# A graph network and slice attention on one core: a factor moved out of the relu, one-hot picks, the bias as a gathered row, and a three-pass middle product

## The diff under test

- A tile's sum is no longer multiplied by `dinv[i]` in the middle layers. It is relu(sum + b / dinv) * dinv, with `dinv * cinv` applied at the eviction of the product (`out_scale`), now by ScalarE. `1 / dinv` is kept in a second table in device memory, `root_rows`.
- `pick` is a plain one-hot matrix there. Its last row (slot 127) holds `1 / dinv` of the tile's nodes, loaded by SyncE, and row 127 of each gathered buffer holds the bias, so the matmul with `pick` adds the bias. A tile now has 127 slots for others.
- The last layer has the factor `dinv` in its picks (from a broadcast load of `dinv` for four tiles at a time) and the bias in slot 127 with 1.0; its bias matmul is gone.
- The middle product uses a high and a low part of each operand in float32r, in three passes (`split_product`, which was there before). ScalarE makes the high part with the relu, VectorE the low part.
- Own rows get eight buffers and picks sixteen in the middle layers; own rows are loaded eleven tiles ahead, and the loops are unrolled sixteen times. The last layer's SyncE and VectorE loops are unrolled eight times.
- In the flagged case the own rows are read from the general sums, by a branch on SyncE; the gathers have no branch any more.

The diff, cut to its core:

```diff
@@ weights
-                    (gb_sb[:], spread(gb[LAYERS - 1], [[1, D]])),
...
-                        for l in range(LAYERS):
-                            sp.dma_start(gbT[:, l, :], gb[l].rearrange("(f p) -> p f", p=P)).then_inc(loaded, 16)
...
+                    later = gw_sb[:, 1:LAYERS, :, :]
+                    ch.link(nc.vector.tensor_copy(gw_parts[0][:], later))
+                    ch.link(nc.vector.tensor_tensor(gw_parts[1][:], later, gw_parts[0][:], ALU.subtract))
@@ factors
-                        V.tensor_tensor(dinv[:], raised[:], cinv[:], ALU.mult).then_inc(masked, 1)
-                        for k, (lo, w) in enumerate(CH):
-                            dve.wait_ge(turned, k + 1)
-                            V.tensor_copy(by_tile[0:w, k, :], ps_t[0:w, :]).then_inc(copied, 1)
+                        chain.link(V.tensor_tensor(root_of[:], dinv[:], raised[:], ALU.mult))
+                        V.tensor_copy(dinv[:], raised[:]).then_inc(masked, 1)
+                        for i in range(2):
+                            for k, (lo, w) in enumerate(CH):
+                                dve.wait_ge(turned, i * len(CH) + k + 1)
+                                V.tensor_copy(by_tile[i][0:w, k, :], ps_t[0:w, :]).then_inc(copied, 1)
...
+                    ch.link(V.tensor_tensor(out_scale[:], cinv[:], dinv[:], ALU.mult))
@@ graph_layer
-    B, G = BUFFERS, AHEAD
+    B, G, O, K = BUFFERS, AHEAD, 8, 16
...
+                for i in range(G):
+                    sp.dma_start(others[i][P - 1:P, :], k["b"].rearrange("(a n) -> a n", a=1)).then_inc(bias_in, 16)
+
+                def load_roots(t):
+                    if t.at % ROWS == 0:
+                        b, m = t.slot(K), ROWS if t.g is not None else min(ROWS, NT - t.at)
+                        if t.reused(K):
+                            wait_apart(sp, sums, t.plus(ROWS - K).n, c.passed)
+                        sp.dma_start(pick[P - 1:P, b:b + m, :].rearrange("a k n -> a (k n)"),
+                                     roots[:, bass.ds(t.n * P, m * P)]).then_inc(root_in[b // ROWS], 16)
...
-                for t in steps(sp, -8, NT, 2 * NEAR, end=NT, ahead=8, buffers=2 * NEAR):
-                    at(t, 6, load_own)
-                    at(t, 0, store_y)
-                    if find:
-                        at(t, 8, load_near)
+                    for t in steps(sp, -14, NT, K, end=NT, ahead=14, buffers=K):
+                        at(t, 14, load_roots)
+                        at(t, 11, load_own)
+                        at(t, 0, store_y)
...
-                pool.wait_ge(cleared, G)
+                pool.wait_ge(bias_in, 16 * G)
...
-                    pe.wait_ge(relu_done, t.n + 1)
+                    pe.wait_ge(low_done, t.n + 1)
...
-                        last = nc.tensor.matmul(ps_out[b], hT[:, q, f * P:(f + 1) * P], k["w"][:, f, :],
-                                                start=(f == 0), stop=(f == FC - 1))
+                        last = split_product(nc, ps_out[b], [part[:, q, f * P:(f + 1) * P] for part in hT],
+                                             [part[:, f, :] for part in k["w_parts"]], f == 0, f == FC - 1)
...
+                    V.tensor_scalar(pick[0:P - 1, b, :], iota[0:P - 1, :P], k["slot_node"][0:P - 1, bass.ds(t.n, 1)],
+                                    None, ALU.is_equal).then_inc(picks, 1)
...
+                    V.scalar_tensor_tensor(hT[1][:, q, :], ps_sum[q], 0.0, hT[0][:, q, :], ALU.max,
+                                           ALU.subtract).then_inc(low_done, 1)
+                for t in steps(dve, -4, NT, K, end=NT, ahead=4, buffers=K):
+                    at(t, 4, pick_others)
+                    at(t, 4, scale_own)
+                    at(t, 2, low_part)
...
-                    for f in range(FC):
-                        part = slice(f * P, (f + 1) * P)
-                        last = nc.scalar.activation(hT[:, q, part], ps_sum[q][:, part], ACT.Relu,
-                                                    bias=k["bT"][:, f:f + 1])
-                    last.then_inc(relu_done, 1)
+                    nc.scalar.activation(hT[0][:, q, :], ps_sum[q], ACT.Relu).then_inc(high_done, 1)
...
+                    nc.scalar.activation(y[:, q, :], ps_out[b], ACT.Copy,
+                                         scale=k["out_scale"][:, bass.ds(t.n, 1)]).then_inc(y_done, 1)
@@ last_layer
+                        sp.dma_start(near[:, b, 0:m * P],
+                                     factors[bass.ds(t.n * P, m * P)].partition_broadcast(P)).then_inc(near_in[b], 16)
...
-                for t in steps(sp, -7, NT + 1, B, end=NT, behind=1, ahead=7):
+                    for t in steps(sp, -9, NT + 1, 2 * NEAR, end=NT, behind=1, ahead=9, buffers=2 * NEAR):
...
-                    nc.tensor.matmul(ps_sum[b], k["bias_pick"][:], k["gb_parts"][:], start=True, stop=False)
                     pe.wait_ge(picks, t.n + 1)
                     pe.wait_ge(others_in[o], t.uses(G) * 16 + 16)
-                    nc.tensor.matmul(ps_sum[b], pick[:, q, :], others[o][:], start=False, stop=True).then_inc(sums, 1)
+                    nc.tensor.matmul(ps_sum[b], pick[:, q, :], others[o][:], start=True, stop=True).then_inc(sums, 1)
```

More of the change, by code:

```diff
@@ L227, in gnn_ffn @@
         gw_sb = sb("gw_sb", [P, LAYERS, FC, D])
[L229 to L232, removed]
+        gw_parts = [sb(f"gw_{part}", [P, LAYERS - 1, FC, D], FP32R) for part in ("high", "low")]
         wfx_sb = sb("wfx_sb", [P, FC, INNER])
@@ L690, in _ @@
                     ch.link(V.tensor_reduce(most[:], counts[:], AX.X, ALU.max))
-                    ch.link(V.tensor_scalar(over[:], most[:], float(P), None, ALU.is_gt))
+                    ch.link(V.tensor_scalar(over[:], most[:], float(P - 1), None, ALU.is_gt))
                     ch.link(V.tensor_tensor(over[:], over[:], bad[:, 0:1], ALU.max))
@@ L728, in _ @@
                     ch.link(V.tensor_tensor(deg[:], deg[:], selfs[:], ALU.add))
+                    ch.link(V.tensor_scalar(selfs[:], selfs[:], over[:], None, ALU.add))
         with Phase(nc) as c:
@@ L747, in gnn_ffn @@
             mask = sb("mask", [P, NT], c=c)
-            by_tile = sb("by_tile", [P, -(-NT // P), P], c=c)
+            by_tile = [sb(f"by_tile{i}", [P, -(-NT // P), P], c=c) for i in range(2)]
+            root_of = sb("root_of", [P, NT], c=c)
             ps_sum = ps("ps_sum", [P, NT], c=c)
@@ L969, in gnn_ffn @@
                     NT=NT, D=D, FC=FC, table=tables[l], after=tables[l + 1], ident=ident, iota=iota,
-                    slot_row=slot_row, slot_node=slot_node, slot_dinv=slot_dinv, own_scale=own_scale, cinv=cinv,
-                    dinv_dram=dinv_dram, w=gw_sb[:, l + 1, :, :], bT=gbT[:, l, :], node_sums=node_sums, overflow_i=overflow_i), sb, ps, sem)
+                    slot_row=slot_row, slot_node=slot_node, selfs=selfs, out_scale=out_scale, b=gb[l],
+                    root_dram=root_dram, w_parts=[part[:, l, :, :] for part in gw_parts], node_sums=node_sums,
+                    overflow_i=overflow_i), sb, ps, sem)
             else:
@@ L1284, in graph_layer @@
     NT, D, FC, ident, iota = (k[n] for n in ("NT", "D", "FC", "ident", "iota"))
-    B, G = BUFFERS, AHEAD
+    B, G, O, K = BUFFERS, AHEAD, 8, 16
     with Phase(nc) as c:
-        own = sb("own", [P, B, D], c=c)
+        own = sb("own", [P, O, D], c=c)
         scaled_own = sb("scaled_own", [P, B, D], c=c)
@@ L1290, in graph_layer @@
         row = sb("row", [P, RING], I32, c)
-        pick = sb("pick", [P, B, P], c=c)
-        hT = sb("hT", [P, B, D], c=c)
+        pick = sb("pick", [P, K, P], c=c)
+        hT = [sb(f"hT_{part}", [P, B, D], FP32R, c) for part in ("high", "low")]
         y = sb("y", [P, B, D], c=c)
@@ L1297, in graph_layer @@
         cleared = sem("cleared", c)
-        own_in = [sem(f"own_in{i}", c) for i in range(B)]
+        bias_in = sem("bias_in", c)
+        own_in = [sem(f"own_in{i}", c) for i in range(O)]
+        root_in = [sem(f"root_in{i}", c) for i in range(K // ROWS)]
         others_in = [sem(f"others_in{i}", c) for i in range(G)]
@@ L1303, in graph_layer @@
         sums = sem("sums_done", c)
-        relu_done = sem("relu_done", c)
+        high_done = sem("high_done", c)
+        low_done = sem("low_done", c)
         outs_done = sem("outs_done", c)
@@ L1316, in _ @@
             def _(sp):
+                over = flagged(sp, k["overflow_i"])
+                roots = k["root_dram"].rearrange("n a -> a n")
                 sp.wait_ge(cleared, G)
[L1318 to L1332, removed]
+                for i in range(G):
[7 more added lines that the diff above has]
+                                     roots[:, bass.ds(t.n * P, m * P)]).then_inc(root_in[b // ROWS], 16)
                 def store_y(t):
@@ L1337, in store_y, with program, load_own @@
                     sp.dma_start(tile_rows(k["after"], t), y[:, b, :]).then_inc(y_out[b], 16)
-                for t in steps(sp, -8, NT, 2 * NEAR, end=NT, ahead=8, buffers=2 * NEAR):
```

(128 more changed lines are left out.)

99 lines of the change are left out of this document (42 added, 57 removed).

## The program it belongs to

```python
def gcn_norm(row, col, n):
    deg  = segment_sum(ones, row);     dinv = where(deg > 0, deg ** -0.5, 0)
    cdeg = segment_sum(dinv[row], col); cinv = where(cdeg > 0, cdeg ** -0.5, 0)
    return dinv[row] * cinv[col]
def gcn_conv(x, W, b, row, col, val, n):
    h = x @ W
    return segment_sum(val[:, None] * h[col], row) + b
# graph part: x = layernorm(input); edge_index = stack([src, dst]), dst has a self edge per node
for W, b in ((W0, b0), (W1, b1), (W2, b2)):
    x = relu(gcn_conv(x, W, b, row, col, val, n))
x2 = input + x
# slice attention over layernorm(x2): softmax of logits per head (8 heads of 64) gives w,
# tokens = w^T @ x per head, attention between the tokens, spread back with w, output projection
out = x2 + spread_back(...)
```

## Where the time went without the edit

| what | value |
|---|---|
| median of 3 runs | 4967.52 us (4966.58 to 4968.48) |
| the profiled execution, and the span of its profile | 4964.3 us, 4962.6 us |
| TensorE matmuls busy in the span | 4517.4 us (91%) |
| VectorE, ScalarE, GpSimd busy | 3609.0 us (73%), 2293.1 us (46%), 2135.3 us (43%) |
| DMA | 875.89 MB, mean 176 GB/s |
| first and last start of the two middle layers' sums (L1385) | 1296.6 us, 2586.4 us |

### One profiled run, no edit

How to read it: one execution, slowest core, us unless ns; L and a number is a source line. 1 busy time by engine, 2 the same in 40 slices (tenths; PEclk the granted TensorE clock), 3 DMA queues, 4 the chain that set the end, 5 groups by cost and what they waited for, 6 DMA issues and landing times. The chain is left out here.

```text
span 4962.6 us, 123706 instructions
## 1 busy us (share of the span) xinstructions
PE 4517.4 (91%) x26001; PEld 3664.5 (74%) x26001; DVE 3609.0 (73%) x10962; ACT 2293.1 (46%) x9585; POOL 2135.3 (43%) x3277
## 2 busy tenths in 40 slices
PE   1796665999899998999989999999999998999999
PEld 1332222888787877888877888888888886899999
DVE  5998445777466665666658888888888886677777
ACT  0000000666433333344337888888888885233333
POOL 0564665322466665766654444444444441000000
PEclk9998999999999999999999999999999998999999
DMA  1000001777677876777765555655656553788888
GB/s 27 0 0 2 0 0 39 250 242 243 185 233 234 233 230 195 212 211 209 209 186 167 182 183 181 183 181 182 182 182 183 181 182 99 251 284 284 282 285 266
DMA packets 796090, 875.89 MB, mean 176 GB/s; under 512 B 111128, under 2 KB 663857, under 8 KB 796036
## 3 DMA queue, kind: packets, MB, share of 16 engines
q1 hardware_dynamic: 680436, 746.75, 47.7%
q0 software_dynamic: 63984, 77.31, 6.9%
q10 hardware_dynamic: 51616, 51.26, 3.1%
HBM read 592.72 MB, written 358.90 MB: 192 GB/s over the span
## 5 line engine op out<-in xcount | busy, mean ns | idle before, releaser
L1361 POOL DMA_INDIRECT others<-features,row x782 | 790.7, 1011 | 431.4 <-issue 164.2
L1758 ACT ACTIVATE ex<-ps_log,nmx 128x64 f32<-128x64 f32 x3128 | 931.6, 324 | 26.6 <-DVE nmx L1700 1.1
L1453 ACT ACTIVATE hT<-ps_sum,gbT 128x128 f32<-128x128 f32 x1564 | 488.6, 363 | 816.9 <-PE ps_sum L1385 805.0
L1395 PE MATMUL ps_out<-gw_sb,hT 128*128 128x256 f32 x3128 | 805.1, 380 | 0.0
L1631 PE MATMUL ps_tok<-xn,w 128*128 128x256 f32 x3128 | 739.0, 379 | 0.6 <-DVE w L1713 0.6
L1758 ACT ACTIVATION_READ_ACCUMULATOR ex<-ps_log,nmx 128x1 f32 x3128 | 678.4, 217 | 0.0
L1436 DVE TENSOR_SCALAR y<-ps_out,cinv 128x256 f32<-128x256 f32 x782 | 378.1, 483 | 400.5 <-PE ps_out L1395 398.0
L1631 PEld LDWEIGHTS ps_tok<-xn,w 128*128 128x128 f32 x3128 | 593.9, 190 | 82.0 <-DVE w L1713 1.3
L1385 PE MATMUL ps_sum<-pick,others 128*128 128x128 f32 x3128 | 569.2, 277 | 2.9 <-DMA others<-features,row 2.9
L1395 PEld LDWEIGHTS ps_out<-gw_sb,hT 128*128 128x128 f32 x3128 | 535.6, 191 | 40.8 <-issue 0.4
L1581 POOL DMA_INDIRECT others<-features,row x391 | 427.5, 1093 | 176.6 <-POOL row L145 86.9
(11 more groups left out here) (312 smaller groups left out, 9453.7 us busy)
## 6 DMA issues: line engine op xcount, KB each, us to landing
own<-features SPq DMA_DIRECT2D x1173, 128.0 KB
features<-y SPq DMA_DIRECT2D x782, 128.0 KB
slice_weights<-w SPq DMA_DIRECT2D x391, 256.0 KB
o_w<-slice_weights SPq DMA_DIRECT2D x195, 512.0 KB
x_rows<-y SPq DMA_DIRECT2D x391, 128.0 KB
xres<-in_x SPq DMA_DIRECT2D x390, 128.0 KB
o_x<-x_rows SPq DMA_DIRECT2D x195, 256.0 KB
out<-o_o SPq DMA_DIRECT2D x195, 256.0 KB
```

The lines of the kernel that those rows point to most:

```text
L1361: nc.gpsimd.indirect_dma_start(out=others[b][:], out_offset=None, in_=source[0:NT * P, :], in_offset=bass.IndirectOffsetOnAxis(ap=row[:, r ...
L1395: last = nc.tensor.matmul(ps_out[b], hT[:, q, f * P:(f + 1) * P], k["w"][:, f, :], start=(f == 0), stop=(f == FC - 1))
L1453: last = nc.scalar.activation(hT[:, q, part], ps_sum[q][:, part], ACT.Relu, bias=k["bT"][:, f:f + 1])
L1758: nc.scalar.activation(ex[:, b, part], ps_log[b][:, part], ACT.Exp, bias=nmx[:, b, h:h + 1], accum_out=tot[:, b, h:h + 1]).then_inc(exp_do ...
```

## Expected

It took load waits to bound the first middle layer, TensorE the second and last, with GpSimd's 1.50 us a tile next in the middle layers; 66 + 15 + 59 - 10 = 130 us saved gives 4838 us, range 4765 to 4920.

## Measured

Change in run time: -1.9%.

The changed kernel takes 4875.73 us (median; 4872.59 to 4877.51), the kernel before 4967.05 us on the same chips: a ratio of 0.9812 (95% interval 0.9800 to 0.9824), 91 us less. The forecast was 4838 us, 130 less, with 4765 to 4920 us as the range.

What follows compares the result with a forecast made beforehand.

Steps and rivals of the forecast that it cites:

- the first middle layer waited for loads, and would gain 66 us: First middle layer: deeper buffers and the single-partition factor load remove load waits, 1.70 to 1.53 us a tile, 66 us.
- the load of factors to one partition: First middle layer: single-partition load of factors, credited together with deeper buffers for removing load waits, 66 us in all.
- the second middle layer would gain 15 us: Second middle layer: cheaper product, its gain cut by GpSimd's unchanged 1.50 us a tile; 1.53 expected, saving 15 us.
- TensorE would need 1.45 us a tile: Middle layers: six single-pass matmuls at 0.72 to 0.79 us replace four records at about 0.87, from 1.57 us a tile.
- the two engines' new work: Middle layers: VectorE swaps eviction for the low part, ScalarE gains the eviction; both under 1.2 us a tile, off the path.
- The feared chain from sum over ScalarE and VectorE to the product: Middle layers: strongest way to slower; products wait 0.3 us, 1.75 us a tile, ending near 5,060 us; slower overall 0.07.
- the last layer's bias matmul would give 0.15 us a tile, 59 us: Last layer: dropping the bias matmul saves 0.11 to 0.20 us a tile, say 0.15 over 391 tiles, 59 us.
- start-up would cost 10 us: Start of each layer: bias rows loaded before the first gather, splitting weights and the second factor table cost some 10 us.

## Looking back

### Why the prediction was right about the direction and the range, and wrong about the last layer

The main cause of the 91 us, and the largest single part of them: the first middle layer no longer waits for late own rows. With own rows in eight buffers and loaded eleven tiles ahead, and nothing else of the change, the kernel before went from 4967 to 4926 us, and its first middle layer from 663.1 to 619.1 us. The last layer gave 15 us, the three-pass product 3 and 6 in the two middle layers, the rest of the change 16 and 14 there, and about 7 are lost again where the layers start. The two savings on TensorE that the forecast priced, a cheaper middle product and one matmul less in the last layer, were mostly not paid out, because other engines kept the pace.

**That the first middle layer waited for loads, and would gain 66 us.** Right: 63.6 us. The wait of the scaled own rows on their load is in the waits of 300 us of that layer before, and not in those of 250 us after. These are the lines from before (who waited for whom: us in total, times, longest):

```profile
PE ps_sum L1381 <- DVE scaled_own L1428: 19.6, 30, 1.4
DVE scaled_own L1428 <- DMA own<-features: 18.9, 31, 1.6
```

Of the 63.6 us, 44 are the own rows alone, more buffers and earlier loads together. The forecast had named, beside them, the load of factors to one partition in place of the broadcast to all; dropping the broadcast was not needed for those 44, as its transfers were still there in that run.

**That the second middle layer would gain 15 us, since GpSimd's pace cuts what TensorE saves.** The number was right, 19.8 us, and so was the limit: GpSimd's four gathers and one row copy start over every 6.00 us, 1.50 us a tile. With the row copy made for eight tiles instead of four, an edit that makes neither the matmuls nor the transfers smaller, both middle layers fell from 599.5 and 594.2 to 557.0 and 553.1 us. Behind that pace the three-pass product is worth little: the changed kernel with the full float32 product has layers of 602.7 and 600.5 us. The same exchange with GpSimd at 1.40 us a tile is worth 44 and 46 us. A forecast from TensorE's column alone, 1.57 less 1.38 us a tile, would have promised 74 us in the second layer.

The source of the gain was not what the forecast said, and that the number came out is in part luck. It took TensorE's 1.57 us a tile before as work, because the engine was busy in 299 of 300 us, and let the cheaper product bring it down. The product gave 6 of the 19.8 us; the other 14 came with the float32 product in place. A tile before took TensorE 1.53 us where it did not wait: its product of one tile starts at 2301.45 us, that of the next at 2302.98,

```profile
2302.98 1.03 PE L1395 MATMUL ps_out<-gw_sb,hT 128*128 128x256 f32 x4
```

and its weight loads waited 10.1 us in 300 for ScalarE's relu, a wait that is gone after the change.

The Trainium skill, "Perfetto Trace Analysis", section "DMA Instruction — SWDGE (GPSIMD)", says that the record of such a DMA ends when its descriptors are generated and not when the data have moved. The trace agrees: before the change, the first gather of the second middle layer is recorded from 1971.38 to 1972.41 us, and the matmul on its rows starts at 1974.42 us, 2.0 us behind the record's end. So the 1.50 us a tile is the pace at which GpSimd issues the gathers, not the time in which a gather lands.

**That TensorE would need 1.45 us a tile.** Too high: 1.38 us, of which the product is 0.80, a trifle above the estimate of 0.72 to 0.79. The sum started from 1.57 us, of which only 1.53 was TensorE's work. From 1.53 the product itself saves 0.06 us (0.86 to 0.80), and the sum ahead of it 0.09: its last pair of float32 records takes 0.14 us from start to start ahead of the three-pass product and 0.23 ahead of the float32 one. It had no consequence, as GpSimd's 1.50 lay above both.

**That the two engines' new work would stay off the path.** Right: VectorE is busy 180 of 300 us and ScalarE 169 in the second middle layer, and the waits of TensorE there end at gathered rows, not at the low part. The feared chain from sum over ScalarE and VectorE to the product cost nothing that the trace shows.

**That the last layer's bias matmul would give 0.15 us a tile, 59 us.** This is the step that failed, and it is most of the distance from 130 to 91 us. The layer gave 14.7 us. With the bias matmul left out of the kernel before and nothing put in its place, the layer was shorter by 8.5 us and the kernel by 16. The matmul's own time was sized rightly. That TensorE was the limit before was also near the truth. A stretch of 300 us of the last layer, and one tile of it, before the change (first line: stretch, busy time and instructions of TensorE, its weight loads, VectorE, ScalarE and GpSimd, granted clock, DMA share, GB/s; then the turn of the normalised tile, 0.23 us behind the last product and so without a wait):

```profile
3400.00:3700.00 300.00, 300.00 (x1441) 245.79 (x1439) 262.73 (x757) 252.71 (x1363) 142.85 (x247) 1.00 0.60 182
...
3506.92 0.40 PE L1172 MATMUL ps_log<-wlog_high,xnT_low 128*128 128x512 f32 x1
3507.15 0.42 PE L1612 MATMUL ps_pair<-ident,xn 128*128 128x128 f32 x2
...
3507.96 1.89 PE L1631 MATMUL ps_tok<-xn,w 128*128 128x256 f32 x8
```

From the turn to the tokens that is 0.81 us; without the bias matmul and without a wait it is 0.66 us (3500.64 to 3501.30 in the changed kernel), or 0.65 in other tiles, so the matmul cost 0.15 to 0.17 us a tile. TensorE's own work without it is 3.79 us (below), so before it was 3.94 to 3.96 us, of the 3.97 that a tile took. What the forecast left out is what stands right behind: a loop through other engines of about 3.9 us a tile, so that only 0.04 us of the saving was paid.

ScalarE takes the tiles in this order: copy of the turned tile t+1, eight exponentials of tile t, normalisation of t+2. TensorE can turn t+2 only then, and ScalarE's next copy waits for that turn. ScalarE's timeline in the changed kernel:

```profile
3501.57 0.32 ACT L1778 ACTIVATE ex<-ps_log,nmx 128x64 f32<-128x64 f32 x1
...
3503.89 0.64 ACT L1768 ACTIVATE xn<-y,shift,rstd 128x255 f32<-128x255 f32 x1
3505.06 0.38 ACT L1761 ACTIVATE xnT_high<-ps_pair 128x256 fp32r<-128x256 f32 x1 [0.53 <-PE ps_pair L1629]
...
3509.36 0.32 ACT L1778 ACTIVATE ex<-ps_log,nmx 128x64 f32<-128x64 f32 x1
```

and TensorE's beside it, where the turn starts 0.41 us behind the last product instead of 0.23:

```profile
3504.18 0.40 PE L1174 MATMUL ps_log<-wlog_high,xnT_low 128*128 128x512 f32 x1
3504.59 0.44 PE L1629 MATMUL ps_pair<-ident,xn 128*128 128x128 f32 x2
```

After the turn come the sum, the tokens and the logits of t+2 on TensorE, their maximum on VectorE, and only then the exponentials of t+2. From the first exponential of t to that of t+2 the lines give 7.79 us (3501.57 to 3509.36), 3.90 us a tile; over the whole layer a tile takes 3.93, against 3.97 before the change. With the normalisation put between the fourth and fifth exponential the layer fell from 1532.9 to 1472.7 us, 3.78 us a tile, which is TensorE's own work (0.22 for the turn, 0.45 for the sum, 1.54 for the tokens and 1.58 for the logits make 3.79). So the missing 44 us, and 16 more, were in ScalarE's order: the whole kernel with it took 4810 us, 59 less than the changed kernel. In 300 us the turn started over 0.30 us behind the last product in 8 of 75 tiles before the change, in 39 of 76 after it, and in none of 79 with the new order. Whether that order would have paid in the kernel before, without the change, was not run; an estimate from 3.97 less 3.94 us a tile is 12 us at most.

The Trainium skill, "Perfetto Trace Analysis", section "Identifying the Most-Contended Engine", holds that the busy share of matmuls is not a good measure of how close a kernel is to its roofline, because pipelined matmuls look smaller in the trace. The trace agrees: TensorE counts as busy for 299 of 300 us of the changed kernel's last layer while its turn waits in about every other tile.

**That start-up would cost 10 us.** About right, 7 us. The gap between the two middle layers grew by 5 us (14.0 to 18.8). There the gathers now start behind the bias rows: GpSimd waits 3.44 us for them between clearing its buffers and its first row copy, where 0.62 us passed before, and the first load of own rows is issued 5.3 us behind the clearing; before, it was issued at once. The gap before the last layer grew by 0.6 us, and the first middle layer starts 1.3 us later.

**What stays open.** With own rows ahead alone the middle layers took 619.1 and 614.8 us; with all of the change but the three-pass product 602.7 and 600.5. These 16 and 14 us belong to the rest: one relu of 0.38 us on ScalarE in place of two halves in 0.62, the eviction moved to ScalarE, the picks without a factor and in sixteen buffers, the broadcast load gone. The trace of the kernel before with own rows ahead still has TensorE waiting 12.6 us in 300 for ScalarE's relu and 6.6 us for the scaled own rows in the first middle layer, and that of the changed kernel with the full float32 product has neither; which of the parts removed them was not tried. Nor was it tried which of the two, eight buffers or the earlier issue, the own rows needed.

### What to carry to other kernels

A matmul engine that is busy all the time in the profile is not proof that its work alone sets the pace, and where it does, the next limit can be just behind: here a saving of 0.15 to 0.17 us a tile met a loop 0.04 us away. Look for a weight load or matmul that waits a little in every tile, and add up the loop that it closes over the other engines before pricing a saved matmul. Price a saving on one engine only down to the next engine's period, gaps between its instructions included (GpSimd is busy 209 of 300 us here and is still the limit, since each gather is followed by 0.30 us and each row copy by 0.87). And look for a late load that appears in only one of two similar stages, as it can be a cheap gain; buffers and an earlier issue took 44 us off one layer with no arithmetic changed.

### What was not expected of the hardware

A single float32r pass of 256 columns costs 0.12 us from start to start, but the first one behind a float32 matmul 0.20 us (it starts at 2302.53 us and the next at 2302.74). The pair of float32 records ahead of it takes 0.14 us instead of 0.23, so the two together cost no more. Behind GpSimd's row copy of 0.20 us the engine stands idle for 0.87 us before the next gather, against 0.30 between two gathers, so that halving the number of copies was worth 82 us in 4869.
